# Issuing the loads of the later weights in the first attention's block

### What is the reference?

```python
x = x + latent_attention(layernorm(x), ...)       # 16 heads
x = x + top2_ffn(layernorm(x), ...)
x = x + linear_attention_small(layernorm(x), ...)
x = x + top2_ffn(layernorm(x), ...)               # same weights as the first
x = x + linear_attention_large(layernorm(x), ...)
x = x + expert_choice_ffn(layernorm(x), ...)
x = x + delta_rule_mixer(layernorm(x), ...)
x = x + expert_choice_ffn(layernorm(x), ...)
```

### Which lines change?

The issues of the 34 loads are no longer given to the short block in front of the latent attention but to SyncE inside the latent attention's block. SyncE still waits for their landing in the short block behind the attention.

```diff
@@ latent_attention
         with nc.Block() as block:
+            if sh.on_sync:
+                block.sync(sh.on_sync)
 
             @block.tensor
             def _(pe):
@@ build
             for k in second:
                 sync.dma_start(w[k], weights_in[k]).then_inc(second_sb, 16)
 
+        sh.on_sync = fetch_second
+
         def wait_second(sync):
             sync.wait_ge(second_sb, 16 * len(second))
@@ build
         for n, layer in enumerate(LAYERS):
-            finish_stats(sh, f"norm{n}", {0: fetch_second, 1: wait_second, 4: fetch_late, 5: wait_late}.get(n))
+            finish_stats(sh, f"norm{n}", {1: wait_second, 4: fetch_late, 5: wait_late}.get(n))
             layer(sh, w)
```

### What does the profiler show before the change?

One profiled execution on the slowest core, in us unless ns is written; L12 is line 12 of the kernel. 1 busy time (PEld: TensorE's weight loads), 2 busy tenths in 40 slices (PEclk: granted clock), 3 DMA queues, 4 the chain that ended last, 5 costly groups with the idle time before them and its releaser, 6 DMA issues. The chain is left out here.

```text
span 5568.9 us, 150206 instructions
## 1 busy us (share of the span) xinstructions
PE 4883.0 (88%) x60328; PEld 3315.6 (60%) x60328; DVE 3366.0 (60%) x6450; ACT 2020.4 (36%) x3674; POOL 530.4 (10%) x482
## 2 busy tenths in 40 slices
PE   5999959989959999999999979997888888857997
PEld 2555544446644457888888857784444444436786
DVE  4655558878858875555555554444666666664444
ACT  2444424446624444444444422222222222222222
POOL 2444400002200000000000000000111111110000
PEclk9999969999969999999999969998999999977999
DMA  2000014320025430000000000000000000000001
GB/s 78 0 0 0 0 43 80 75 46 1 0 38 81 79 76 0 0 0 0 0 0 0 0 0 0 0 0 19 20 20 20 20 20 20 20 10 0 0 0 30
DMA packets 72591, 111.26 MB, mean 20 GB/s; under 512 B 7280, under 2 KB 36176, under 8 KB 71888
## 3 DMA queue, kind: packets, MB, share of 16 engines
q1 hardware_dynamic: 71552, 105.63, 9.0%
q10 hardware_dynamic: 720, 0.67, 0.0%
HBM read 82.07 MB, written 4.72 MB: 16 GB/s over the span
## 5 line engine op out<-in xcount | busy, mean ns | idle before, releaser
L1484 DVE SCALAR_TENSOR_TENSOR large_f<-large_qk_ps,large_e 128x512 f32<-128x512 f32 x257 | 177.8, 692 | 437.6 <-ACT large_e L1444 437.6
L1331 PE MATMUL large_o_ps<-large_v,large_A 128*128 128x65 f32 x3072 | 395.6, 278 | 4.1
L1331 PEld LDWEIGHTS large_o_ps<-large_v,large_A 128*128 128x128 f32 x3072 | 362.1, 191 | 38.3 <-issue 10.8
L499 ACT ACTIVATE latent_probs<-latent_ring 128x1024 f32<-128x1024 f32 x192 | 186.1, 1021 | 222.0 <-PE latent_ring L386 222.0
L1495 DVE TENSOR_TENSOR large_A<-large_scores,large_mask 128x768 f32<-128x768 f32 x256 | 242.9, 949 | 7.3 <-PE large_scores L1331 7.3
L584 DVE TENSOR_REDUCE latent_part<-latent_ring 128x8 f32<-128x1024 f32 x132 | 154.9, 1215 | 148.3 <-PE latent_ring L362 148.3
L1331 PE MATMUL large_scores<-large_f 64*128 64x256 f32 (+1 forms) x2048 | 238.2, 349 | 0.0
L1331 PEld LDWEIGHTS large_scores<-large_f 64*128 64x128 f32 x2048 | 181.3, 186 | 86.1 <-issue 74.3
L1442 ACT ACTIVATE large_neg<-large_qk_ps 128x512 f32<-128x512 f32 x257 | 153.4, 597 | 217.1 <-PE large_qk_ps L1331 217.1
L1953 PE MATMUL delta_wide_bank<-delta_xT,delta_wtap 128*128 128x512 f32 x408 | 212.1, 653 | 19.4 <-DVE delta_outs L2343 16.5
L1453 ACT COPY large_yT<-large_yT_ps 128x256 f32<-128x256 f32 x256 | 95.3, 372 | 357.0 <-PE large_yT_ps L1392 357.0
(11 more groups left out here) (475 smaller groups left out, 11489.6 us busy)
## 6 DMA issues: line engine op xcount, KB each, us to landing
ffn_b_gB<-ffn_b_route SPq DMA_DIRECT2D x16, 2048.0 KB, 15.6
ffn_d_gB<-ffn_d_route SPq DMA_DIRECT2D x16, 2048.0 KB, 15.8
delta_prod<-delta_v_f SPq DMA_DIRECT2D x272, 70.0 KB
weights_in_turn<-F_w_dram SPq DMA_DIRECT2D x2, 2048.0 KB, 10.2
out_dram<-x SPq DMA_DIRECT2D x1, 4096.0 KB, 15.9
consts<-const_dram ACTq DMA_DIRECT2D x1, 514.5 KB, 3.6
weights_in_turn<-B_w1T_dram SPq DMA_DIRECT2D x1, 512.0 KB, 3.6
weights_in_turn<-B_w3T_dram SPq DMA_DIRECT2D x1, 512.0 KB, 4.3
```

The source lines that it names most:

```text
L499: act.activation(probs[u][:, 8 * p:8 * p + 8, :], pair(T_SLOT[u][p]), ACT.Exp, scale=SCALE).then_inc(expd.sem, 1)
L1331: return pe.matmul(out, lhsT, rhs, start=start, stop=stop, **k)
L1484: vec.scalar_tensor_tensor(f[:, p % 2, :], QK[:], 0.0, e[:, p % 2, :], ALU.max, ALU.add).then_inc(f_ready.sem, 1)
```

### How long did it take before?

| | before |
|---|---|
| median of three runs | 5576.12 us (5575.97 to 5577.95) |
| profiled execution, its own time | 5570.62 us |
| its span | 5568.9 us |
| PE busy | 4883.0 us (88%) |
| DVE busy | 3366.0 us (60%) |
| ACT busy | 2020.4 us (36%) |
| DMA queue q1 | 105.63 MB, 9.0% of 16 engines |
| first issue of the 34 loads (`B_gateT`) | starts at 23.78 us, 0.36 us long |
| PE in 300 to 400 us (latent attention) | 95.29 us busy, granted clock 1.00 |

### What did the forecast say?

The prediction took SyncE's load issues to bound the short block before the attention. From 5576.1 us it took 16.2, giving 5559.9, and with half a microsecond of contention about 5560; it stated 5560.2 us, range 5554 to 5566.

### Faster or slower?

About level: a run takes 0.26% less time than it did.

| | before | after |
|---|---|---|
| median of 14 runs each, timed together | 5576.05 us (5567.57 to 5584.08) | 5562.74 us (5555.36 to 5572.32) |
| profiled execution, its own time | 5570.62 us | 5561.84 us |
| its span | 5568.9 us | 5560.1 us |
| first matmul of the attention | 43.24 us | 26.82 us |

The ratio of after to before is 0.9974, 95% interval 0.9967 to 0.9981: 14.5 us less, with 10.6 to 18.4 us in the interval (the ratio's distance from 1, times 5576.05). The medians differ by 13.3 us.

The account below looks back on a forecast made before the run.

Parts of the forecast that it names:

- What held the short block open: Block computing mean and deviation before the attention: SyncE issues loads until 42.35 us, VectorE ends at 26.16; no compute engine binds.
- The size of the saving: Start of the attention: first matmul at 27.05 us in place of 43.24, removing 16.19 us with nothing running in parallel.
- the step between the blocks: From the short block's end to the attention's first matmul: 0.89 us, taken behind SyncE's last issue and added to 26.16.
- the old start: First matmul of the attention in the kernel before: 43.24 us, from which the new start of 27.05 was subtracted.
- The sum itself: Whole kernel: 5576.1 - 16.2 = 5559.9 us, and with half a microsecond of contention about 5560.
- No new wait, and contention of 0 to 1 us: Attention, over 600 us: hides 18.57 us of issues, next wait comes behind it; memory traffic costs its beginning 0 to 1 us.
- The granted clock as the way to a slower kernel: Whole program 16 us earlier: forty-three more busy microseconds at 0.50 cost 21.5 us, giving 5581.4; slower by over 0.2%: chance 0.02.
- The scatter behind the fifth layer: No place named: smaller shifts of the granted clock, a few us either way, make most of the range.

### Why was the prediction right, and where it was not?

The main cause is shown: 34 load issues at mostly 0.43 to 0.59 us each on SyncE kept the barrier of the short block in front of the attention closed after VectorE had long finished. With them inside the attention, TensorE's first matmul starts at 26.82 us in place of 43.24, and the kernel takes 5562.74 us in place of 5576.05, ratio 0.9974 (0.9967 to 0.9981). The forecast was 5560.2 us with a range of 5554 to 5566.

- **What held the short block open.** The prediction said SyncE's issues, and not compute or transfers. Right. With 34 loads of at most 8 columns of the same weights added there, the gain vanished (ratio 1.0006, first matmul at 41.36 us); with the eight largest loads issued there, 4.1 MB of 5.89, TensorE started at 29.57 us. The kernel before shows as much by itself: its last load landed 5.7 us after its issue at 41.51, at 47.2 us, and TensorE had started at 43.24.
- **The size of the saving.** It was put at 16.19 us: the first matmul at 27.05 us in place of 43.24. The new start was met within 0.23 us, of which 0.14 is the step between the blocks: the prediction took the 0.89 us behind SyncE's last issue, and behind VectorE's last operation it is 0.75. The weak term is the old start, taken from a single profile in which one issue lasted 1.78 us and the last 0.84 us where most take 0.43. In a second profile of the same kernel the first matmul starts at 42.16 us, and in a third, with only the seventh layer left out, at 41.62. Set against profiles of the changed kernel (26.82, 26.86 and 26.55 us, the last again without the seventh layer) the starts move by 16.42, 15.30 and 15.07 us. This is the term of the sum that was mis-sized, by up to 1.1 us. The sum itself, 5559.9 us with half a microsecond for contention, makes 5560.4, and 5560.2 was stated.
- **No new wait, and contention of 0 to 1 us.** No new wait came: after the change the transfers had ended by about 50 us, over 630 us ahead of the wait for them. In the first pair of profiles the attention took 659.0 us without the transfers beside it and 659.0 us with them, although the DMA engines were busy for all of its first part (share 1.02 from 30 to 46 us). A second profile of the changed kernel has 659.7 us, but the unchanged kernel without its seventh layer has 659.8, so no contention above about a microsecond shows. The Trainium skill, "DMA: Bandwidth & Descriptors", section "Rules for kernel authors", advises to issue a DMA early, compute, and wait on its semaphore late. The kernel before did so for the landing and still lost 15 to 16 us, because the issuing itself stood in front of a barrier.
- **The granted clock as the way to a slower kernel.** A slower kernel did not come. Over the second to the fifth layer the two kernels' stages have the same lengths within 0.2 us (534.3, 306.6, 533.3 and 533.1, 1168.0), and the stretch at the lower level of 1.2 GHz behind the attention slid along: it began at 705.1 us before and at 688.5 after, and is 92.2 us long in both. There the clock followed the work and not the program's age. In the mixer it was less steady: 211.3 us at the lower level before and 226.8 after, but a second profile of the unchanged kernel has 230.8. The Trainium skill, "TensorE: Matmul & The Clock Gate", section "Part 1: The HAM clock gate", says that the clock follows how busy TensorE has been; by that rule, the traces agree.
- **The scatter behind the fifth layer.** The prediction allowed a few microseconds either way, and named the clock for them. The size was right, the place was not named, and the clock is at best a part of it. The profiled pair shows only 8.8 us of gain, and read alone it suggests that the change costs 7.9 us in the mixer. It does not: two profiles of the unchanged kernel have mixers of 1207.6 and 1218.4 us, two of the changed kernel 1215.5 and 1217.6. What makes that layer vary is open. In the two profiles of the unchanged kernel its time at the lower clock was 211.3 and 230.8 us, and TensorE's waits without a releaser in it 79.0 and 86.5 us; but with the 34 small loads added in front of the attention the layer took 1217.8 us with 209.9 us at the lower clock.

The saving at the front and the measured gain agree: 15.1 to 16.4 us of earlier start, and 14.5 us (10.6 to 18.4) and 16.2 us (10.6 to 21.8) in two separate comparisons. Without the mixer the changed kernel took 4350.35 us in place of 4367.95.

### What carries over to other kernels?

Look in each short block for an engine that issues transfers longer than the others compute: the price is the number of issues times the time of one (here mostly 0.47 us from one to the next), nearly whatever number of bytes they carry, and it falls away if the issues move into a long block in which that engine is idle. Judge a gain of 0.3% by a stage's start in the trace, where it stood clear at 15 to 16 us, and before a loss in a distant layer is blamed on the change, profile the unchanged kernel a second time.

### What did the runs show of the hardware that was not expected?

- **An issue gets longer when many bytes are queued.** Most issues took 0.43 us; behind eight loads of together 4.1 MB single ones took 1.27, 2.30 and 2.25 us. With 34 loads of at most 8 columns in the first block, 0.13 MB in all, the longest took 0.59 us. Where an issue is not held up in this way, the size of its load hardly matters: in the kernel before a load of 512 KB (`B_w2T`) and one of 0.5 KB (`G_rb2c`) both took 0.43 us to issue.
- **The page's clock of 1.00 at the start need not mean full speed.** The clock's first record in the trace of the kernel before comes at 73.6 us. Ahead of it, the windows view gives 1.00:

```profile
42.50:60.00 17.50, 9.57 (x27) 5.54 (x28) 2.44 (x8) 6.85 (x22) 7.05 (x26) 1.00 0.16 51
```

But the same two projections take twice as long there as behind the rise, in the timeline of that kernel:

```profile
52.02 1.22 PE L284 MATMUL latent_front_ps<-latent_xT,latent_wq 128*128 128x256 f32 x2 [0.46 <-ACT latent_xT L473]
...
90.82 0.59 PE L284 MATMUL latent_front_ps<-latent_xT,latent_wq 128*128 128x256 f32 x2
```

The durations, 1.22 and 0.59 us, tell the level; the empty column does not.
